# Where the side projections stand beside the attention of a fused graph layer: 4 + 2 + 0 pieces for each four heads in place of 3 + 2 + 1 and 3 + 3 + 0

**Trace summary.** The page is one execution under the profiler, slowest core; times in us unless marked ns, Lnnn a source line. Parts: engine busy times, 40 slices in busy tenths (PEclk is TensorE's granted clock), DMA queues, the critical chain, the costliest instruction groups (busy, mean ns, idle before and its releaser), DMA issues. The chain is left out here.

```text
span 3257.2 us, 64550 instructions
## 1 busy us (share of the span) xinstructions
PE 3206.2 (98%) x24140; PEld 2688.6 (83%) x24140; DVE 1681.6 (52%) x4599; ACT 1410.5 (43%) x3885; POOL 1484.4 (46%) x1130
## 2 busy tenths in 40 slices
PE   8999999999999999999999799999999999999998
PEld 7788888888888888888888688888888888888886
DVE  4555555555555555555555454444444444444444
ACT  5666666666666666666666521111111111111111
POOL 1455555555656555555555333333333333222234
PEclk9999999999999999999999899999999999999999
DMA  3223233332333232332322421111111111111110
GB/s 130 60 75 76 76 75 76 76 82 72 76 82 76 76 77 75 78 76 73 82 73 76 119 86 52 52 52 52 52 52 52 52 52 49 29 40 44 46 52 26
DMA packets 521794, 217.68 MB, mean 67 GB/s; under 512 B 385472, under 2 KB 465344, under 8 KB 521536
## 3 DMA queue, kind: packets, MB, share of 16 engines
q1 hardware_dynamic: 521536, 214.24, 24.9%
HBM read 148.14 MB, written 66.06 MB: 66 GB/s over the span
## 5 line engine op out<-in xcount | busy, mean ns | idle before, releaser
L831 PE MATMUL proj_ps<-matrices 128*128 128x256 f32 (+1 forms) x2560 | 814.0, 318 | 8.1 <-DVE matrices L1158 4.1
L832 PE MATMUL proj_ps<-matrices 128*128 128x256 f32 (+1 forms) x2560 | 779.7, 305 | 0.0
L833 PE MATMUL proj_ps<-matrices 128*128 128x256 f32 (+1 forms) x2560 | 779.6, 305 | 0.0
L1612 ACT ACTIVATE hid<-hid_ps,b_c 128x512 f32<-128x512 f32 x256 | 176.6, 690 | 1156.5 <-PE hid_ps L1555 1156.5
L1046 ACT ACTIVATE probs<-quad_ps,neg_max 128x256 f32<-128x256 f32 x1024 | 468.7, 483 | 197.1 <-DVE neg_max L1181 197.1
L831 PEld LDWEIGHTS proj_ps<-matrices 128*128 128x128 f32 x2560 | 487.6, 190 | 74.4 <-issue 33.9
L1653 DVE CAST hid_hi<-hid 128x512 fp32r<-128x512 f32 x256 | 157.0, 613 | 721.0 <-ACT hid L1612 721.0
L833 PEld LDWEIGHTS proj_ps<-matrices 128*128 128x128 f32 x2560 | 487.9, 191 | 22.2
L832 PEld LDWEIGHTS proj_ps<-matrices 128*128 128x128 f32 x2560 | 488.4, 191 | 16.3
L1181 DVE CUSTOM_DVE_ANT_0 quad_ps<-quad_ps,mask 128x256 f32<-128x256 f32 x1024 | 397.5, 460 | 200.2 <-PE quad_ps L900 187.1
L1553 PE MATMUL hid_ps<-z_t_hi,matrices 128*128 128x512 f32 x1024 | 399.3, 390 | 6.0 <-PEq L414 5.3
(11 more groups left out here) (128 smaller groups left out, 5348.7 us busy)
## 6 DMA issues: line engine op xcount, KB each, us to landing
pe<-x SPq DMA_DIRECT2D x32, 512.0 KB, 3.5
pe_rows<-pe SPq DMA_DIRECT2D x32, 512.0 KB, 2.8
pe_again<-pe_rows SPq DMA_DIRECT2D x32, 512.0 KB, 4.0
node_rows<-rows SPq DMA_DIRECT2D x64, 256.0 KB, 2.9
z_blocks<-node_rows SPq DMA_DIRECT2D x64, 256.0 KB, 4.3
z<-node_rows SPq DMA_DIRECT2D x16, 1024.0 KB, 6.8
xr<-x SPq DMA_DIRECT2D x16, 1024.0 KB, 8.2
out<-xr SPq DMA_DIRECT2D x64, 256.0 KB, 2.0
```

Source lines behind the costliest of these rows:

```text
L831: mm(out, stat_hi, mov_hi, start=first, stop=False)
L832: mm(out, stat_hi, mov_lo, start=False, stop=False)
L833: return mm(out, stat_lo, mov_hi, start=False, stop=last)
```

**Starting point.**

| | before |
|---|---|
| time, median of 3 runs | 3259.52 us (3257.28 to 3260.59) |
| the profiled execution: time / span | 3259.02 / 3257.2 us |
| PE busy | 3206.2 us (98% of the span) |
| ACT busy / DVE busy / POOL busy | 1410.5 / 1681.6 / 1484.4 us |
| 200 to 1000 us of the span (attention): PE busy of 800 | 799.95 us, granted clock 1.00 |
| one batch of attention (two halves) | about 28 + 28 = 55.9 us for four quads |
| matmuls of a q or k piece | 12, each 0.12 us after the one before |
| DVE's or ACT's split of a q or k group | 0.88 us each |

**Task.**

```python
# x: (32, 256, 512), adj: (32, 256, 256); 8 heads of 64; all float32
h  = relu(layernorm(x))                                   # "pe"
def attn(q, k, v, mask):                                  # 256 x 256 scores for each head
    w = softmax(where(mask > 0, q @ k.T * SCALE, -inf))
    return w @ v
edge = ln(attn(lin(h, q1), lin(h, k1), lin(h, v1), adj.T) + h) * g1 + b1      # attention 1
node = attn(lin(h, q2), lin(edge, k2), lin(edge, v2), adj)                    # attention 2
node = ln(h + node) * g2 + b2
out  = x + ln(node + lin(gelu(lin(node, w1)), w2)) * g3 + b3                  # feed-forward, 2048 wide
```

**Change tried.** The side pieces of a quad stood in three places: after the scores, between the transposes and the first weighting, and between the two weightings. Now four follow the scores and two stand ahead of the weighting; the third place is gone from PE's list. ACT and DVE split groups 3 and 6 in the first place of their lists, ahead of copying the probabilities (ACT) and of `head_rows` (DVE). ACT splits group 4 ahead of its copy of the first weighted pair.

```diff
 SIDE_PIECES = [
-    ([(2, 0), (2, 1), (3, 0)], [(3, 1), (4, 0)], [(4, 1)]),
-    ([(5, 0), (5, 1), (6, 0)], [(6, 1), (7, 0), (7, 1)], []),
+    ([(2, 0), (2, 1), (3, 0), (3, 1)], [(4, 0), (4, 1)]),
+    ([(5, 0), (5, 1), (6, 0), (6, 1)], [(7, 0), (7, 1)]),
 ]
-SIDE_SPLITS = [([2], [3], [4]), ([5], [6, 7], [])]
+SIDE_SPLITS = [([2, 3], [], [4]), ([5, 6], [7], [])]
...
                     weigh_values(h, 2 * q)
-                    side_pieces(h, q, 2)
                     weigh_values(h, 2 * q + 1)
...
                     side_splits(h, q, 1)
                     if h.is_second:
                         weight_hi(WEIGHTS_IN_QUADS[q])
+                    side_splits(h, q, 2)
                     late.heads_out(act, h, 2 * q)
-                    side_splits(h, q, 2)
```

More of the change, by code:

```diff
@@ L39 @@
 SIDE_PIECES = [
-    ([(2, 0), (2, 1), (3, 0)], [(3, 1), (4, 0)], [(4, 1)]),
-    ([(5, 0), (5, 1), (6, 0)], [(6, 1), (7, 0), (7, 1)], []),
-]
-SIDE_SPLITS = [([2], [3], [4]), ([5], [6, 7], [])]
-SECOND_PIECES = [([(2, 0), (2, 1), (3, 0)], [(3, 1)], []), ([], [], [])]
+    ([(2, 0), (2, 1), (3, 0), (3, 1)], [(4, 0), (4, 1)]),
+    ([(5, 0), (5, 1), (6, 0), (6, 1)], [(7, 0), (7, 1)]),
+]
+SIDE_SPLITS = [([2, 3], [], [4]), ([5, 6], [7], [])]
+SECOND_PIECES = [([(2, 0), (2, 1), (3, 0)], [(3, 1)]), ([], [])]
 SECOND_SPLITS = [([2], [3], []), ([], [], [])]
@@ L49 @@
 FIRST_EDGES_SPLITS = [0, 1, 4, 5, 6, 7]
-END_PIECES = [([(2, 0), (2, 1), (3, 0)], [(3, 1)], []), ([], [(0, 0), (0, 1), (1, 0), (1, 1)], [])]
+END_PIECES = [([(2, 0), (2, 1), (3, 0)], [(3, 1)]), ([], [(0, 0), (0, 1), (1, 0), (1, 1)])]
 END_SPLITS = [([2], [3], []), ([], [0, 1], [])]
-LAST_PIECES = [([(6, 1), (7, 0), (7, 1)], [], []), ([], [], [])]
+LAST_PIECES = [([(6, 1), (7, 0), (7, 1)], []), ([], [])]
 LAST_SPLITS = [([6, 7], [], []), ([], [], [])]
```

**Effect.** Change in run time: +0.22%.

| | before | after |
|---|---|---|
| time, median | 3259.52 us (13 runs, 3257.28 to 3261.37) | 3266.54 us (13 runs, 3263.75 to 3270.06) |
| ratio | | 1.0022, 95% interval 1.0014 to 1.0031 |
| profiled execution: time / span | 3259.02 / 3257.2 us | 3270.06 / 3268.3 us |
| 25 batches in the middle of the attention | 1396.5 us, 55.86 each | 1405.6 us, 56.23 each |

The kernel became slower by 7.0 us. The profiled execution of after is the slowest of its 13 and stands 11.0 us above before's; the 25 batches make 9.1 of them.

A forecast was written before the change was run, and what follows sets the result against it. PE was taken to bound the attention; about 1.4 us lost against 0.66 won gave 0.8 us a batch net, 24 us over 30 batches, reduced somewhat to predict 3275 us, range 3245 to 3295.

The forecast's parts named there:

- The saving: Quad 0: joining the two weightings saves PE 0.33 us a half, 0.66 us a batch, 20 us over 30 batches.
- The path of the loss: DVE: later transposes and an earlier split of group 3 delay the rows and `pe`, so PE waits at (4, 0) and (7, 0).
- The size of the waits: PE waits 0.6 to 0.7 us a batch ahead of (4, 0), 0.8 us ahead of (7, 0), together about 1.4 us.
- the slack of the rows' path: Rows' path through POOL, DMAs and back: said to be serial with no slack, maxima starting straight after the transposes at 1034.33.
- the 2.2 of the forecast: Attention 1, quad 0: maxima and exponentials were to come about 2.2 us late against the scores.
- the first wait: PE ahead of piece (4, 0): the split of group 2 ends too late, 0.6 to 0.7 us of waiting a batch.
- The split of group 3 ahead of `head_rows`: DVE, quad 0: adds about 0.4 us to the 1.44 us of the later transposes, some 1.85 us in all.
- the second wait: PE ahead of piece (7, 0): `pe` copied 2 us late, split of group 5 follows; 0.8 us more, the less certain.
- the one piece of cover that was forecast: Quad 0 of attention 1: the additional piece on PE covers 1.44 us of the lateness of maxima and exponentials.
- The discount: Something taken off the 24 us net loss over 30 batches, since each wait is a small difference of long sums; 3275 us predicted.

The follow-up runs named there:

- the saving alone: Against the kernel before: only the third piece of quad 0 moved ahead of the first weighting, transposes and DVE's list left in place; 3240.75 us, ratio 0.9945.

**Why the prediction was right in direction and too large in size.**

**The main cause.** The kernel is slower because the fourth piece ahead of the transposes delays two chains that PE depends on, over DRAM and back: the normalised rows of attention 1, and the `pe` of a later batch. With the third piece moved behind the transposes and ahead of the weightings, and the transposes left where they were, the kernel took 3240.75 us against 3259.13 for before. With the piece ahead of the transposes and the splits in their old order it took 3262.09, and with the new order of the splits as well, which is the change, 3266.54. With both trips over DRAM taken off the changed kernel, so that no block waits for its store, it took 3235.60.

**The saving: right.** The forecast was 0.33 us a half from joining the two weightings. Quad 0 of attention 2 went from 14.24 to 13.91 us in each of the 25 batches that were measured in the trace, and the saving alone made the kernel 18.4 us faster, of about 20 forecast.

**The path of the loss: right.** It was forecast that the rows of attention 1 would start on their trip to DRAM later, that the maxima and exponentials in quad 0 of the next half of attention 1 would be late for it, and that PE would wait at piece (4, 0), the first behind that quad's transposes, for the split of group 2. The trip of `pe` would be late too and keep piece (7, 0), which has that place in quad 1, waiting for the split of group 5. Both waits are there, and they are separate: with the rows' trip taken off the first went and the second stayed (0.74 us a batch, 3257.81 us); with the new order only in halves of attention 1 the second alone was there (0.59 us, 3262.46 us); with it only in halves of attention 2 PE waited for the exponentials, as nothing covered the lateness (3300.67 us).

**The size of the waits: too large, and this is the step that failed.** "Together about 1.4 us lost against 0.66 won" was 1.08 us: 0.44 ahead of (4, 0) where 0.6 to 0.7 was said, and 0.64 ahead of (7, 0) where 0.8 was said. So the net loss was 0.37 us a batch in the profiled execution, in place of 0.8. The term that was mis-sized is the slack of the rows' path, put at nothing: "it has no slack" was read from a single batch, in which the blocks were turned 0.39 us ahead of the scores and the maxima began at 1034.33. But that is 1.13 us after the scores (1033.20), the earliest of all 25 batches, and the time at which they begin in attention 2 too, where no blocks are turned. So there the scores set it and not the blocks. Over the 25 batches the blocks were turned 0.56 us ahead in the mean, and the maxima can follow 1.38 us behind, so DVE stood ready some 0.3 us before they could start. The blocks came 2.13 us later against the scores, near the 2.2 of the forecast; the first maxima only 1.77 us later, and the first wait is 0.2 us shorter than forecast.

The 2.13 us hide two errors that cancel. The split of group 3 ahead of `head_rows` was put at 0.4 us and costs 0.18: with the splits in their old order DVE waits for PE's transposes of the heads anyway, and `head_rows` starts at 9.15 in place of 9.33 us. The store of the rows was issued 1.62 us later (19.70 in place of 18.08 us after the first scores of the half of attention 2), not 1.85, but the last load of blocks landed 1.81 us later. The 0.19 us more arose between the issue of the store and the landing of the loads, and why is open. Of the second wait it is known that the store of `pe` was issued 1.8 us later in place of the 2; how the rest of the 0.8 shrank to 0.64 was not followed.

**The spread was not in the forecast at all.** The trips vary by 1.8 us from batch to batch, and it is the DMAs that vary: in the kernel before, the first store of the rows is issued 18.07 to 18.08 us after the first scores of the half of attention 2, and the last load lands 26.81 to 28.71 us after them. So a wait is not the difference of two means. The one ahead of (4, 0) is what the first maxima come later than 2.6 us after their scores, 1.4 us more than before, about the one piece of cover that was forecast. At their mean of 2.96 that would be 0.36 us; the mean of the waits is 0.44, since the batches that come early give nothing back. It was present in 14 of 25 batches and ran up to 1.50 us, the one ahead of (7, 0) in 22 and up to 1.88. The total moves from run to run, 3263.75 to 3270.06 us, where the runs of before lie within 4.1 us; that the varying waits do this fits, but was not shown.

**The discount.** The sum gave 24 us and the forecast took it down to 15.5 for its uncertainty; 7.0 was measured (11.0 in the execution whose trace was read, the slowest). By the median the net loss is 0.23 us a batch and the waits some 0.9, an estimate from 7.0 us over 30 batches and the 0.66 won. The direction held, the central figure was twice too large.

In the kernel before, a store of 256 KB of these rows lands 2.9 us after its issue in the median and a load of 128 KB of blocks, half the size, 3.2 us after, and the first load is issued when the last store has landed. So the trip costs two landings one after the other, however early it starts. The Trainium skill, page "DMA: Bandwidth & Descriptors", section "Anatomy of one DMA — SWDGE (gpsimd) path", puts about 2 us of a DMA that GpSimd issues down to a fixed part, most of it the wait until the last byte is confirmed written. The DMAs here are issued by SP, and no run here takes that part by itself; that the half-sized load does not land sooner agrees with a large part that does not go with the size.

**What to carry to other kernels.**

A piece of work moved ahead of an operation does not only fill that engine's wait; it delays everything that the operation releases. Follow the longest chain that starts there, over DRAM too, to the next place where the busy engine needs its end, and compare with the slack over many rounds, not one. Ask too what the next step on that chain waits for besides: where it waits for something else, the chain has slack. Where a reordering joins two things and also moves a third, take the two apart: here the join alone was worth 18 us, and whether the piece stood behind the transposes or ahead of them made 21 us with the splits in the same order (3240.75 and 3262.09).

**What the hardware showed beyond that.**

In the kernel with the new order only in halves of attention 2, PE waits for the exponentials in every one of the 25 batches, and in some of them its clock fell as well. The windows of that kernel (3300.67 us): stretch, length, busy time and count of PE, PEld, DVE, ACT and POOL, granted clock, DMA share and GB/s.

```profile
365.40:372.50 7.10, 6.18 (x62) 5.84 (x60) 4.18 (x17) 2.36 (x10) 3.21 (x4) 1.00 0.32 50
372.50:377.00 4.50, 3.13 (x43) 2.88 (x44) 2.00 (x8) 3.80 (x13) 2.45 (x2) 0.63 0.17 37
377.00:380.00 3.00, 3.00 (x16) 3.00 (x15) 0.17 (x1) 2.96 (x6) 2.53 (x2) 0.50 0.11 38
```

And PE's timeline there:

```profile
372.51 0.46 PE L923 MATMUL quad_ps<-ident,probs 64*128 64x64 f32 x8 [0.93 <-ACT probs L1052]
374.33 0.69 PE L923 MATMUL quad_ps<-ident,probs 64*128 64x64 f32 x8 [1.36 <-ACT probs L1052]
...
377.26 0.41 PE L837 MATMUL proj_ps<-matrices 128*128 128x256 f32 x1
377.47 0.41 PE L838 MATMUL proj_ps<-matrices 128*128 128x256 f32 x1
```

Before the two waits of 0.93 and 1.36 us the granted clock was 1.00, which is 2.4 GHz; behind them, from 377 to 380 us, it is 0.50, 1.2 GHz, and the matmuls of 256 columns follow each other at 0.21 us in place of 0.12. In 5 of the 25 batches the block of two pieces behind the transposes took 4.2 to 5.0 us in place of 3.06, together 7 us more, of the 12 that this kernel lies above the middle of what was expected of it. Each of these 5 batches had two such waits, the second of 1.36 us; in other batches of this kernel with two waits, the second just as long, the clock stayed at 1.00.

It also fell behind a single wait, in one batch of the kernel with the new order only in halves of attention 1. PE waited 1.98 us there for the split of group 5, and the clock, 1.00 up to the end of the wait, was 0.50 behind it, which cost that batch 1.6 us:

```profile
1006.31 0.51 PE L836 MATMUL proj_ps<-matrices 128*128 128x512 f32 x1 [1.98 <-DVE k_lo L1178]
```

The windows of the wait and behind it:

```profile
1004.30:1006.30 2.00, 0.03 (x2) 0.02 (x1) 1.97 (x5) 1.76 (x4) 1.42 (x2) 1.00 0.24 72
1007.00:1009.00 2.00, 2.00 (x6) 1.57 (x5) 0.00 (x0) 0.00 (x0) 1.92 (x3) 0.50 0.00 0
```

In the changed kernel, whose longest single wait there was 1.81 us (1.88 by the starts), the granted clock stayed at 1.00 all through the 25 batches. That the clock has these two levels, the lower one after PE has been idle, is what the Trainium skill states, page "TensorE: Matmul & The Clock Gate", section "Part 1: The HAM clock gate (the "warmup" mystery)"; the traces show both levels, and each fall in the batches came with such waits. How much waiting brings a fall is not shown here.
